# Cross-attention keys and values of three layers made ahead, in layer 0, with new engine orders and PSUM banks in the blocks

### What does this kernel compute?

```python
# layer 2, for each of 16 items; layers 1 and 3 have the same parts
x = x + g_sa * (_attend(q, k, v) @ sa_proj_w + sa_proj_b)      # self-attention, 16 heads of 16
xn = _ln(x)
q = _heads(xn @ q_w + q_b)
kv = (context @ kv_w + kv_b).reshape(B, S, 2, H, HD)           # B, S = 16, 77
k = kv[:, :, 0].transpose(0, 2, 1, 3)
v = kv[:, :, 1].transpose(0, 2, 1, 3)
x_ca = _attend(q, k, v) @ ca_proj_w + ca_proj_b
x = x + x_ca
xm = _ln(x) * (1.0 + sc_ff) + sh_ff
h = jax.nn.gelu(xm @ fc1_w + fc1_b, approximate=True)
x = x + g_ff * (h @ fc2_w + fc2_b)
```

### What does the change do?

Layer 0 gets a second, smaller pipeline beside the first: the 16 x 77 = 1232 context tokens are taken in ten tiles of up to 128, one per step. A tile is loaded, normalized, turned (plain and normalized), multiplied with the key and value weights of layers 1, 2 and 3, split into parts, and stored in HBM in the layout in which the blocks want it. All of that goes through the one PSUM bank gb. In the blocks the context's transposes, matmuls and evictions are gone; two DMAs load a unit's key rows and one its values, into two buffers each. The lists of all five engines in the blocks are in a new order, and most PSUM banks of the blocks are given out anew.

```diff
+        kc_rows = scratch("cross_keys", (3, 2, HD, 3, NPAIR, NB * NC_TOK))
+        vc_rows = scratch("cross_values", (3, NB * NC_TOK, NH * VW))
...
+            def load_tile(w):
+                if not live_tile(w):
+                    return
+                if w:
+                    e.wait_ge(*S["ktt"].at(w - 1))
+                n = tokens_of(w)
+                e.dma_start(kv_x[0:n, :], context_rows[P * w:P * w + n, :]).then_inc(S["ktx"].sem, 16)
+
+            def store_keys_values(w, i):
+                if not live_tile(w):
+                    return
+                n = tokens_of(w)
+                e.wait_ge(*S["ktlo"].at(w, i + 1))
+                for hf in range(2):
+                    for j, part in enumerate((0, 0, 1)):
+                        e.dma_start(kc_rows[i, hf, :, j, :, P * w:P * w + n],
+                                    kv_k[hf::2, i, part, :, 0:n].bitcast(F32)).then_inc(kv_stored[i].sem, 16)
+                e.dma_start(vc_rows[i, P * w:P * w + n, :], kv_v[0:n, i, :, :].rearrange("k h c -> k (h c)")
+                            ).then_inc(kv_stored[i].sem, 16)
...
+            def tile_out(w):
+                if not live_tile(w):
+                    return
+                e.wait_ge(*S["ktt"].at(w))
+                if w:
+                    e.wait_ge(*S["ktp"].at(w - 1))
+                e.activation(kv_xT[:, :, :], gb.ap[:, :, :], ACT.Copy).then_inc(S["ktT"].sem, 1)
+
+            def tile_keys_high(w, i):
+                if not live_tile(w):
+                    return
+                n = tokens_of(w)
+                e.wait_ge(*S["ktp"].at(w, i + 1))
+                if w:
+                    e.wait_ge(*kv_stored[i].at(w - 1))
+                else:
+                    e.wait_ge(*S["kw"].at(0))
+                for m in range(CC):
+                    ac = e.activation(kv_k[:, i, 0, m, 0:n], gb.ap[:, 0, m * P:m * P + n], ACT.Identity,
+                                      bias=kv_bk[:, i, m:m + 1])
+                ac.then_inc(S["kthi"].sem, 1)
...
+            def tile_values(w, i):
+                if not live_tile(w):
+                    return
+                n = tokens_of(w)
+                e.wait_ge(*S["kthi"].at(w, i + 1))
+                if w:
+                    e.wait_ge(*kv_stored[i].at(w - 1))
+                else:
+                    e.wait_ge(*S["kw"].at(0))
+                    e.wait_ge(*S["ktone"].at(0))
+                e.tensor_tensor(kv_v[0:n, i, :, 0:HD], gb.ap[0:n, 1, :].rearrange("p (h d) -> p h d", d=HD),
+                                kv_bv[0:n, i, :].rearrange("p (h d) -> p h d", d=HD), ALU.add).then_inc(S["ktv"].sem, 1)
+
+            def tile_keys_low(w, i):
+
+                if not live_tile(w):
+                    return
+                n = tokens_of(w)
+                e.wait_ge(*S["kthi"].at(w, i + 1))
+                for m in range(CC):
+                    lo = e.scalar_tensor_tensor(kv_k[:, i, 1, m, 0:n], gb.ap[:, 0, m * P:m * P + n], kv_bk[:, i, m:m + 1],
+                                                kv_k[:, i, 0, m, 0:n].bitcast(F32), ALU.add, ALU.subtract)
+                lo.then_inc(S["ktlo"].sem, 1)
...
+            def tile_turned(w):
+                if not live_tile(w):
+                    return
+                n = tokens_of(w)
+                e.wait_ge(*S["ktxn"].at(w))
+                turn(gb, S["ktT"], w)
+                for i, src in enumerate((kv_x, kv_xn)):
+                    for k in range(CC):
+                        mm = e.transpose(gb.ap[:, i, k * P:k * P + n], src[0:n, k * P:(k + 1) * P], ident[0:n, 0:n])
+                mm.then_inc(S["ktt"].sem, 1)
+
+            def tile_keys_values(w, i):
+
+                if not live_tile(w):
+                    return
+                n, src = tokens_of(w), 1 if i == 0 else 0
+                if i == 0:
+                    e.wait_ge(*S["ktT"].at(w))
+                    if w == 0:
+                        e.wait_ge(*S["kw"].at(0))
+                turn(gb, S["ktlo"], w, i + 1)
+                for m in range(CC):
+                    for k in range(CC):
+                        e.matmul(gb.ap[:, 0, m * P:m * P + n], kv_w[:, i, k, m * P:(m + 1) * P],
+                                 kv_xT[:, src, k * P:k * P + n], start=(k == 0), stop=(k == CC - 1))
+                for k in range(CC):
+                    mm = e.matmul(gb.ap[0:n, 1, :], kv_xT[:, src, k * P:k * P + n], kv_w[:, i, k, D:2 * D],
+                                  start=(k == 0), stop=(k == CC - 1))
+                mm.then_inc(S["ktp"].sem, 1)
+
             for n in range(2, N_ITER):
                 f, g = n - 1, n - 2
                 experts_in(g, 0)
                 input_turned(f)
                 context_turned(f)
+                tile_turned(n - 3)
                 experts_in(g, 1)
                 keys_values(f)
                 experts_in(g, 2)
+                tile_keys_values(n - 3, 0)
                 scores(f)
                 experts_out(g, 0)
+                tile_keys_values(n - 3, 1)
                 experts_in(g, 3)
+                tile_keys_values(n - 3, 2)
...
-        B_QXT, B_MT, B_XT, B_QK, B_KQ, B_RB, B_QQ, B_DOWN, B_OC, B_KMT, B_CXT, B_V, B_CT, B_RA, B_KV, B_T = (
-            g0, o1, g0, g0, o0, o0, o1, g1, o0, g0, o0, o1, o1, g0, o1, o1)
-        B_UP, B_KP = (g1, o0, o0, g1), (g0, o1)
+        B_QK, B_QQ, B_RB, B_DOWN, B_OC, B_CXT, B_KMT, B_QXT, B_V, B_RA, B_T, B_XT, B_MT, B_KQ = (
+            g0, g1, o1, g1, o1, g0, g0, g0, o0, o1, g1, g1, g1, o1)
+        B_UP, B_KP = (o0, g0, o0, o0), (o1, g0)
...
+            def load_cross_keys(a):
                 if not live(a):
                     return
-                if a:
-                    e.wait_ge(*S["K_ct"].at(a - 1))
-                e.dma_start(ctx[:, 0, :], t["ctx_1024"][a % NB, :, :]).then_inc(S["K_ctx"].sem, 16)
-
-            def cross_key_rows_high(a):
+                if a >= 2:
+                    e.wait_ge(*S["B_stp"].at(a - 2))
+                elif a == 0:
+                    e.wait_ge(s_ones, 2)
+                at = a % NB * NC_TOK
+                for hf in range(2):
+                    e.dma_start(kc_cat[a % 2][64 * hf:64 * hf + QROWS, :, 0:NC_TOK].bitcast(F32),
+                                kc_rows[layer(a) - 1, hf, :, :, :, at:at + NC_TOK].rearrange("d i m n -> (d i) m n")
+                                ).then_inc(S[f"K_kcat{a % 2}"].sem, 16)
+
+            def load_cross_values(a):
                 if not live(a):
                     return
-                if a:
-                    e.wait_ge(*S["B_stp"].at(a - 1))
-                else:
-                    e.wait_ge(s_one, 2)
-                high_rows(a, kc_cat, CPAD, kc_hl, S["K_kh"], (0, 0, 1), S["K_kcat"])
-
-            def cross_key_rows_low(a):
-                if live(a):
-                    low_rows(a, kc_cat, CPAD, kc_hl, S["K_kl"], (0, 0, 1), S["K_kcat"])
+                if a >= 2:
+                    e.wait_ge(*S["B_pv"].at(a - 2))
+                at = a % NB * NC_TOK
+                e.dma_start(vc_s[a % 2][:, :, :].rearrange("k h c -> k (h c)"),
+                            vc_rows[layer(a) - 1, at:at + NC_TOK, :]).then_inc(S[f"K_vs{a % 2}"].sem, 16)
...
-            for n in range(0, 57):
-                key_rows_high(n - 4)
-                query_rows_low(n - 4)
-                key_rows_low(n - 4)
-                query_rows_high(n - 4)
-                load_self_gate(n - 4)
-                load_context(n - 4)
-                load_residual(n - 5)
-                store(n - 9)
-                cross_max_rows_out(n - 6, 0)
-                cross_max_rows_out(n - 6, 1)
-                self_sums_out(n - 5)
-                self_recips_out(n - 5)
-                self_pack(n - 5)
-                cross_sums_out(n - 6)
-                load_mlp_gate(n - 7)
-                load_x(n - 2)
-                cross_pack(n - 6)
-                cross_recips_out(n - 6)
-                cross_key_rows_high(n - 5)
-                load_mlp_bias(n - 7)
-                cross_key_rows_low(n - 5)
-                self_max_rows_out(n - 4, 0)
-                self_max_rows_out(n - 4, 1)
-                cross_query_rows_high(n - 5)
-                cross_query_rows_low(n - 5)
+            for n in range(0, 59):
+                cross_query_rows_low(n - 9)
+                cross_query_rows_high(n - 9)
+                key_rows_high(n - 7)
+                query_rows_low(n - 7)
+                key_rows_low(n - 7)
+                query_rows_high(n - 7)
+                load_residual(n - 8)
+                load_cross_values(n - 9)
+                self_sums_out(n - 8)
+                cross_max_rows_out(n - 9, 0)
+                cross_max_rows_out(n - 9, 1)
+                self_pack(n - 8)
+                self_recips_out(n - 8)
+                load_self_gate(n - 7)
+                load_cross_keys(n - 8)
+                store(n - 11)
+                load_mlp_bias(n - 10)
+                load_mlp_gate(n - 10)
```

(228 more changed lines are left out.)

219 lines of the change are left out of this document (91 added, 128 removed).

### What did one profiled run look like?

How to read it: one execution, slowest core, us unless ns; L and a number is a source line. 1 busy time by engine, 2 the same in 40 slices (tenths; PEclk the granted TensorE clock), 3 DMA queues, 4 the chain that set the end, 5 groups by cost and what they waited for, 6 DMA issues and landing times.

```text
span 2847.4 us, 64017 instructions
## 1 busy us (share of the span) xinstructions
PE 2699.1 (95%) x24276; PEld 2327.3 (82%) x24276; DVE 1821.0 (64%) x3778; ACT 1552.9 (55%) x2712; POOL 962.2 (34%) x963
## 2 busy tenths in 40 slices
PE   7999999995799999999999999999999999999997
PEld 6999999994578888878878788788887888888876
DVE  2444444434567777777767777777676777777753
ACT  3444444432366666666556655666565666666652
POOL 3444444331124334334233333242332333323323
PEclk8999999996899999999999999999999999999999
DMA  5122222104344344345354443454535434434321
GB/s 160 60 98 97 88 93 92 51 9 147 77 104 108 94 114 115 97 117 134 102 143 124 103 113 87 110 113 97 140 100 135 127 99 113 107 95 114 96 67 43
DMA packets 280418, 290.63 MB, mean 102 GB/s; under 512 B 90736, under 2 KB 206816, under 8 KB 280112
## 3 DMA queue, kind: packets, MB, share of 16 engines
q1 hardware_dynamic: 268656, 259.65, 36.0%
q10 hardware_dynamic: 11456, 26.88, 3.0%
HBM read 105.33 MB, written 35.85 MB: 50 GB/s over the span
## 4 chain that ended last, share of the span: by engine, by line
PE 44%; SPq 13%; DVE 8%; DMA 6%; issue 4%; ACT 1%; POOL 0%; DVEq 0%; POOLq 0%
SPq L1424 8%; PE gbank L2492 7%; PE obank L2417 6%; PE obank L2332 5%; PE score L2383 3%; PE gbank L2332 3%; PE obank L2339 3%; SPq L1473 2%; DMA qc_cat<-qc_hl 2%; PE score L2397 2%; DVE m_a L2061 2%; PE gbank L2432 2%; DMA q_cat<-q_hl 2%; PE obank L2347 2%; PE score L2446 1%
## 5 line engine op out<-in xcount | busy, mean ns | idle before, releaser
L1774 ACT ACTIVATE p_f<-score 128x1024 f32<-128x1024 f32 (+1 forms) x576 | 562.3, 1021 | 206.0 <-PE score L2397 165.8
L2061 DVE TENSOR_REDUCE m_a<-score 128x4 f32<-128x1024 f32 x384 | 464.0, 1220 | 77.7 <-PE score L2383 75.8
L2492 PE MATMUL gbank<-w_down,h_c 128*128 128x256 f32 x2304 | 386.2, 306 | 1.1 <-ACT h_f L1793 0.9
L1723 POOL TENSOR_TENSOR h_c<-h_f,h_c 128x512 fp32r<-128x512 f32 x192 | 251.9, 1312 | 376.6 <-DVE h_c L2135 366.8
L2492 PEld LDWEIGHTS gbank<-w_down,h_c 128*128 128x128 f32 x2304 | 317.2, 199 | 28.2 <-issue 16.8
L1730 POOL TENSOR_TENSOR y_c<-y_c,res_c 128x512 f32<-128x512 f32 x48 | 79.8, 1662 | 745.0 <-DVE y_c L2225 745.0
L1153 PE MATMUL m_ps<-m_comb,m_w 128*128 128x256 f32 x2304 | 295.5, 284 | 1.5 <-PEq L253 1.5
L1153 PEld LDWEIGHTS m_ps<-m_comb,m_w 128*128 128x128 f32 x2304 | 280.0, 188 | 5.0 <-issue 3.6
L768 POOL TENSOR_TENSOR m_hhl<-m_hf,m_hhl 128x512 fp32r<-128x512 f32 x96 | 125.1, 1303 | 266.8 <-DVE m_hhl L992 266.8
L2417 PE MATMUL obank<-p_f,v_s 128*20 128x256 f32 x3072 | 206.3, 400 | 0.0
L2383 PE MATMUL score<-k_cat,q_cat 48*128 48x256 f32 x1536 | 169.6, 320 | 25.9 <-DMA q_cat<-q_hl 20.1
(11 more groups left out here) (292 smaller groups left out, 5740.7 us busy)
## 6 DMA issues: line engine op xcount, KB each, us to landing
k_cat<-k_hl SPq DMA_DIRECT2D x288, 128.0 KB, 3.5
q_cat<-q_hl SPq DMA_DIRECT2D x288, 128.0 KB, 3.8
qc_cat<-qc_hl SPq DMA_DIRECT2D x288, 128.0 KB, 3.1
split_L<-m_cut SPq DMA_DIRECT2D x36, 512.0 KB, 4.0
x_a<-x_after_L SPq DMA_DIRECT2D x48, 256.0 KB, 2.8
x_b<-x_after_L SPq DMA_DIRECT2D x48, 256.0 KB, 2.8
kc_cat<-kc_hl SPq DMA_DIRECT2D x288, 39.0 KB, 2.0
x_after_L<-y_c SPq DMA_DIRECT2D x32, 256.0 KB, 3.6
```

Source lines behind the costliest of these rows:

```text
L1723: e.tensor_tensor(h_c[:, 1, 2 * i:2 * i + 2, :], h_f[:, i % 2, :, :], h_c[:, 0, 2 * i:2 * i + 2, :].bitcast(F32), ALU.subtract).then_inc(S ...
L1774: e.activation(p_f[i % 4][0:n, :], score[i % 2].ap[0:n, :, :].rearrange("p h n -> p (h n)"), ACT.Exp, scale=SCALE).then_inc(ex.sem, 1)
L2061: e.tensor_reduce(m_a[:, :, i::NPAIR].rearrange("p t h -> p h t"), score[i % 2].ap[:, :, :].rearrange("p h (t k) -> p h t k", t=TT), AX.X, ...
L2492: mm = e.matmul(B_DOWN.ap[:, tt, :], h_c[:, xp, 2 * i + c, tt * P:(tt + 1) * P], W["down"][:, i, wp, c, :], start=(i + wp + xp + c == 0), ...
```

### How long did it take before?

| | |
|---|---|
| time, median of 3 runs | 2843.23 us (2840.86 to 2850.46) |
| profiled execution: its own time, its span | 2849.19 us, 2847.4 us |
| TensorE matmuls (PE) | 2699.1 us busy, 95%, 24276 instructions |
| VectorE (DVE) | 1821.0 us busy, 64%, 3778 |
| ScalarE (ACT) | 1552.9 us busy, 55%, 2712 |
| GpSimd (POOL) | 962.2 us busy, 34%, 963 |
| HBM read, written | 105.33 MB, 35.85 MB |

### What was predicted before the run?

The prediction took TensorE to bound both layer 0 and the blocks. From about 2843 us it took 35 us net for the moved work and 10 us for the orders, added 5 us of waits: 2803 us, range 2755 to 2852.

### Did it help?

The kernel now needs 1.6% less time.

The changed kernel takes 2806.49 us (median of 4 runs, 2801.52 to 2812.65) against 2846.85 us for the kernel before on the same chip: ratio 0.984, 95% interval 0.9813 to 0.9868. It is faster by 40 us by the two medians, and by some 45 us by the ratio; the two profiled executions differ by 47.7 us in their spans (2847.4 and 2799.7 us).

A forecast was written before the change was run, and what follows sets the result against it.

The forecast's parts named there:

- Layer 0 costs 58 to 68 us, plus 5 us of waits for the tiles' one bank: Layer 0: ten context tiles of 5.8 to 6.8 us each add 58 to 68 us; 5 us allowed for bank waits.
- TensorE work taken out of the blocks shortens the end nearly one for one, 98 us: Blocks: context transposes, keys and values removed, 2.05 us in each of 48 units, shorten the end by nearly 98 us.
- The new orders are worth 10 us: Blocks: new orders may remove or add to some 57 us of TensorE idle time; 10 us of gain credited.
- The rival, that new orders would let score matmuls wait 1.5 us more per unit: Blocks: longer waits for query rows and maxima lose 72 us over 48 units, ending near 2875 us; slower overall 0.16.

### Why was the prediction right in its time, and where its sum was wrong?

The forecast of 2803 us and the measured 2806.49 us agree, but two terms of the sum were wrong in size by 41 and 32 us, in opposite directions, and layer 0 took up the rest; that the sum came out so close is luck. **The main cause of the 40 us is the new orders and banks of the blocks: with the keys and values made in layer 0 but the old orders kept, the kernel took 2848.77 us, ratio 1.0008 (0.9987 to 1.003) to the kernel before. With the new orders it took 2806.49 us.** Moving the work out of the blocks was worth nothing in the end until the orders changed.

- **Layer 0 costs 58 to 68 us, plus 5 us of waits for the tiles' one bank.** Nearly right, a little high. The last matmul of layer 0 starts at 702.1 us instead of 648.2, 53.9 us later. No wait of TensorE for that bank is listed: the pieces of a tile stand between long expert matmuls, and TensorE is busy 618.40 of 619 us there. One tile in the kernel after, in order of time:

```profile
313.95 0.38 PE L1437 MATMUL m_ps<-ident,m_kvx 128*128 128x128 f32 x2
314.17 0.38 PE L1437 MATMUL m_ps<-ident,m_kvxn 128*128 128x128 f32 x2
314.31 3.05 PE L1299 MATMUL m_ps<-m_comb,m_w 128*128 128x256 f32 x24
...
321.80 1.05 PE L1452 MATMUL m_ps<-m_kvxT,m_kvw 128*128 128x128 f32 x8
322.68 1.03 PE L1455 MATMUL m_ps<-m_kvw,m_kvxT 128*128 128x256 f32 x4
323.55 1.01 PE L1378 MATMUL m_ps<-m_kqT,m_nx 128*128 128x77 f32 x8
```

  From start to start the four transposes take 0.36 us (314.31 - 313.95), the keys 0.88 us and the values 0.87 us. 0.36 + 3 x 1.75 = 5.6 us per tile and 56 us for ten, by rows. The forecast had 0.59 us for the transposes.

- **TensorE work taken out of the blocks shortens the end nearly one for one, 98 us.** This step failed. With the work gone but the old orders kept, the blocks gave back 56.6 us (first to last cross query projection 1986.6 us against 2043.2), about what layer 0 cost. The forecast took TensorE's small idle share as proof that nothing else was close behind. But the chains of the other engines were hidden by the very work that went. The removed keys and values stood between two up projections on one bank: before, they ran there for 1.53 us (1507.69 to 1509.22). Without them TensorE waited 0.93 us for ScalarE to empty the bank, 41.2 us in 44 such waits, and 98 less 41 is about what came out. The Trainium skill, Perfetto Trace Analysis, section Matmuls, says that independent matmul groups should rotate through PSUM banks, so that one group's evacuation runs beside the next group's matmuls. The trace agrees as far as this wait goes: with the later of the two up projections on another bank it was gone.

- **But that wait was not the only one in reserve.** With the old orders and only the third up projection moved to another bank, the kernel took 2839.1 us (ratio 0.9946, 0.9907 to 0.9984), and 37.0 us of waits for the normalized x stood where there had been none that mattered. The chain from self-attention's output projection over VectorE's residual, statistics and norm to the transposes of the normalized x takes 6.42 us. The kernel before gave it 6.92 us, the old order without the context's matmuls 5.19 us. With TensorE turning the plain x instead (the norm left out of the result) it took 2823.79 us (ratio 0.9897, 0.9835 to 0.996), and a third wait of 15.2 us for the row maxima appeared.

- **The new orders are worth 10 us.** This term was mis-sized: with keys and values made in layer 0 they were worth 2848.77 - 2806.49 = 42 us. From 850 to 2700 us the listed waits of TensorE sum to 76 us with the old orders and to 27 us with the new. The granted clock is the lesser part of it: it averages 0.967 over the ten runs with the old orders and 0.971 over the four of the changed kernel, and if time followed this clock alone that would be some 10 us, an estimate from these two means. The new orders keep the distances that the removed work had kept. In the kernel after, in order of time:

```profile
1486.51 1.99 PE L2467 MATMUL gbank<-o_gated,oT_a 128*128 128x256 f32 x8
...
1493.12 0.66 PE L2451 MATMUL gbank<-ident,xn_b 128*128 128x128 f32 x4
1493.53 1.67 PE L2460 MATMUL gbank<-xT_c,w_up 128*128 128x256 f32 x12
1495.04 1.73 PE L2460 MATMUL obank<-xT_b,w_qc 128*128 128x256 f32 x12
1496.68 0.39 PE L2488 MATMUL gbank<-ident,m_a 128*16 128x128 f32 x2
1496.83 1.68 PE L2460 MATMUL obank<-xT_c,w_up 128*128 128x256 f32 x12
```

  The output projection stands 6.61 us ahead of the transposes of xn_b, with other matmuls between. The second and third up projection (1493.53 and 1496.83) are on different banks, with the cross queries between them. From 780 to 2700 us the wait for the normalized x is down to 1.3 us in this kernel, and none for ScalarE to empty an up projection's bank is listed.

- **The sum.** Layer 0 +54, removed work in the old orders -57, new orders -42: -45 us, near the measured -40 (the first two terms are from single profiled executions, the third from medians). The forecast had +68, -98 and -10.

- **Is the removed work then worth nothing?** No. With TensorE work of the same shapes put back into the changed kernel, 1.90 us per unit or 91 us in all, it took 2878.45 us, 72 us more. In the new orders TensorE's time is mostly what sets the pace. Less the 54 us of layer 0, the new orders would without the move give about 2824 us; this is an estimate, since only TensorE's part was put back and not the evictions and transfers. By it the move alone gives 0, the new orders alone about 22 us, and both together 40. So the orders' share is 42 us if they are counted last and some 22 us if they are counted first; by either count it is more than half.

- **The rival, that new orders would let score matmuls wait 1.5 us more per unit, did not happen.** From 780 us on, the listed waits of TensorE for rows of queries and of maxima sum to 28.2 us in the kernel before and to 5.6 us in the kernel after; the one for cross query rows fell from 13.3 to 4.1 us.

What stays open: which of the five engines' new lists matters most, since they were exchanged only together. Nor is it shown where the last 17 us between 2823.79 and 2806.49 us come from. The traces point to transfers and maxima: from 850 to 2700 us, TensorE waits 25.5 us for query rows and 23.8 us for row maxima in the run with the plain x, against 0.5 and 2.7 us in the changed kernel, where 15.5 us for rows of reciprocals are new. On the chain that ended last, the SyncE queue and the transfers have 18% in the run with the plain x and 5% in the changed kernel.

### What carries over to other kernels?

Before work is taken off a full engine, look at what it separates: two users of one PSUM bank, or the two ends of a chain through other engines. Take the chain's length and the distance that is left without the work; where the distance falls below the chain's length, what is missing is a new wait and has to be subtracted from the gain, and a new order that restores the distance is part of the change's worth. An idle share of 3% tells how much the other engines hold TensorE up now, not how close behind they are.

### What did the runs show that was not expected?

Eight fp32 matmul records of 77 columns take as long from start to start as eight of 128: 0.86 us (1507.69 to 1508.55, before) against 0.88 us (321.80 to 322.68, after). So the keys of a tile of 128 context tokens cost TensorE what those of an item of 77 did, and 30 such pieces cost less than 48.
